# First stage's forward transforms as three products of high and low parts, a pair's transform behind the next pair's star products

### What does this kernel compute?

```python
xp = jnp.einsum('bhwc,mc->bhwm', xc, w_pw1)
xp = star_scale * jnp.square(jax.nn.relu(xp)) + star_bias          # "star"
xf = jnp.fft.rfft2(xp, axes=(1, 2), norm='ortho')                  # forward transform
weight = jnp.einsum('bfc,hwf->bhwc', routeing, cw)                 # routeing: softmax of a small conv net on x
spatial_weight = jnp.einsum('bfc,hwf->bhwc', spatial_routeing, spatial_weights)
xs = jnp.fft.irfft2(xf * weight, s=(H, W), axes=(1, 2), norm='ortho')
out = xp * spatial_weight + xs
out = jnp.einsum('bhwm,dm->bhwd', out, w_pw2)
...
# then LayerNorm, top 2 of 8 experts per token, silu(x w1) * (x w3) w2, weighted sum
```

### Which lines change?

The forward transform takes `fold` and its matrix as high and low float32r parts, in three products for each parity. ScalarE makes the high part of `fold` (`fold_high`), VectorE the low one (`fold_low`); the matrix is split once ahead of the loop. In the loop the transform of pair i-1 is issued behind the star products of pair i, and its copy out of PSUM behind VectorE's `star_scale` of pair i. The transforms of the last two pairs move behind the first filters of the second stage, and the wait for all spectra moves from ahead of the second stage to its first `branch`. The scratch for the descriptors of indirect transfers goes from the default, 16384 bytes of a partition, to 8192.

```diff
+        fold_lo = sb("fold_lo", [P, 2, 2, 512], F32R)
+        fold_hi = sb("fold_hi", [P, 2, 512], F32R)
+        fwd_hl = sb("fwd_hl", [P, 2, 2, P], F32R)
...
 # ScalarE
+            def fold_high(i, u):
+                for e in range(2):
+                    act.wait_ge(S["a_fold"], i * 2 + e + 1)
+                    wait_done(act, S["a_dft"], i * 2 + e - 1)
+                    act.activation(fold_hi[:, e, :], fold[u][e], ACT.Copy).then_inc(S["a_fold_hi"], 1)
...
                 if not last(i, PAIRS):
                     image(i + 1, 1 - u)
+                if not deferred(i):
+                    fold_high(i, u)
                 act.wait_ge(S["a_rw2"], i + 1)
...
             act.wait_ge(S["consts_in"], CONSTS)
+            act.activation(flat(fwd_hl[:, 0]), flat(fwd[:]), ACT.Copy).then_inc(S["fwd_hi"], 1)
             pair_loop(act, phase_a)
-
+            fold_high(PAIRS - 2, 0)
             star_relu(PAIRS - 1)
             star_square(PAIRS - 1)
...
             spatial(0)
+            fold_high(PAIRS - 1, 1)
             for i in range(PAIRS):
                 phase_b(i, i % 2)
...
 # TensorE
             def forward(i, u):
                 for e in range(2):
-                    pe.wait_ge(S["a_fold"], i * 2 + e + 1)
+                    pe.wait_ge(S["a_fold_lo"], i * 2 + e + 1)
                     wait_done(pe, S["a_spec"], i * 2 + e - 1)
-                    pe.matmul(ps_x[e][:, :], fwd[:, e, :], fold[u][e], start=True, stop=True).then_inc(S["a_dft"], 1)
+                    parts = (fold_hi[:, e, :], fold_lo[:, u, e, :])
+                    for n, (ws, xs) in enumerate(((0, 0), (1, 0), (0, 1))):
+                        mm = pe.matmul(ps_x[e][:, :], fwd_hl[:, ws, e, :], parts[xs], start=(n == 0), stop=(n == 2))
+                    mm.then_inc(S["a_dft"], 1)
...
             def phase_a(i, u):
                 if not deferred(i):
                     star_matmul(i, u)
+                if not first(i) and not last(i, PAIRS):
+                    forward(i - 1, 1 - u)
                 if last(i, PAIRS):
                     routing(0)
...
                 pe.matmul(ps_r[:, 0:PIX], rwc[:, :], r1[:, :], start=True, stop=True).then_inc(S["a_rw2"], 1)
-                if not deferred(i):
-                    forward(i, u)
             transposes(0, 0)
             pe.wait_ge(S["consts_in"], CONSTS)
             pe.wait_ge(S["wp_lo"], 1)
+            pe.wait_ge(S["fwd_lo"], 1)
             pair_loop(pe, phase_a)
 
-            pe.wait_ge(S["coef_lo"], 2)
-            forward(PAIRS - 2, 0)
             pe.wait_ge(S["a_rsum"], PAIRS)
             routing(1)
...
+                if i == 0:
+                    pe.wait_ge(S["a_spec"], 2 * PAIRS)
+                    pe.wait_ge(S["r_log"], 2)
                 branch(i, u, 0)
...
             filters(0, range(6))
+            pe.wait_ge(S["coef_lo"], 2)
+            forward(PAIRS - 2, 0)
             forward(PAIRS - 1, 1)
-            pe.wait_ge(S["a_spec"], 2 * PAIRS)
-            pe.wait_ge(S["r_log"], 2)
             for i in range(PAIRS):
                 phase_b(i, i % 2)
...
 # VectorE
+            def fold_low(i, u):
+                for e in range(2):
+                    dve.wait_ge(S["a_fold_hi"], i * 2 + e + 1)
+                    dve.tensor_tensor(fold_lo[:, u, e, :], fold[u][e], fold_hi[:, e, :].bitcast(F32), ALU.subtract)\
+                        .then_inc(S["a_fold_lo"], 1)
...
                 if not deferred(i):
                     star_scale(i)
+                if not first(i) and not last(i, PAIRS):
+                    spectrum_copy(i - 1)
...
                 if last(i, PAIRS):
...
+                    star_scale(PAIRS - 2)
                     routing_low(0)
                     coef_low()
-                    star_scale(PAIRS - 2)
...
                 if not last(i, PAIRS):
                     image_low(i + 1, 1 - u)
                 if not deferred(i):
-                    spectrum_copy(i)
+                    fold_low(i, u)
                     dve.wait_ge(S["a_tr"], i + 1)
                     normalise("a", i + 2, u)
...
             image_low(0, 0)
             normalise("a", 1, 1)
+            dve.wait_ge(S["fwd_hi"], 1)
+            dve.tensor_tensor(flat(fwd_hl[:, 1]), flat(fwd[:]), flat(fwd_hl[:, 0]).bitcast(F32), ALU.subtract)\
+                .then_inc(S["fwd_lo"], 1)
             pair_loop(dve, phase_a)
...
             tap_sums(LATE, PAIRS)
-            spectrum_copy(PAIRS - 2)
+            fold_low(PAIRS - 2, 0)
             star_scale(PAIRS - 1)
...
             filter_products(0, 0, 1)
+            fold_low(PAIRS - 1, 1)
+            spectrum_copy(PAIRS - 2)
             spectrum_copy(PAIRS - 1)
...
-    nc = bacc.Bacc("TRN2", target_bir_lowering=False, num_devices=1)
+    nc = bacc.Bacc("TRN2", target_bir_lowering=False, num_devices=1, dynamic_dma_scratch_size=8192)
```

More of the change, by code:

```diff
@@ L272, in metaformer @@
         xgt_hl = sb("xgt_hl", [P, 2, 2, 2 * P], F32R)
+        sb("star_sums", [P, 2, 512])
+        fold_lo = sb("fold_lo", [P, 2, 2, 512], F32R)
+        fold_hi = sb("fold_hi", [P, 2, 512], F32R)
+        fwd_hl = sb("fwd_hl", [P, 2, 2, P], F32R)
         relu_x, sq_x = buf[:, 0:2, :], buf[:, 2:4, :]
@@ L360, in metaformer @@
             "coef_hi coef_lo coef_in a_stats a_aggr a_eps a_rstd a_norm a_tr a_xl wp_in wp_hi wp_lo a_xc a_xp a_pw a_conv a_rw1 a_relu_s "
-            "a_relu_r a_rw2 a_rsum a_rows a_relu a_sq a_star a_fold a_dft a_spec r_cols r_full r_taps r_mm "
+            "a_relu_r a_rw2 a_rsum a_rows a_relu a_sq a_star a_fold a_fold_hi a_fold_lo fwd_hi fwd_lo a_dft a_spec r_cols r_full r_taps r_mm "
             "r_log r_max r_sub r_exp r_sum r_rec r_norm r_hi r_lo r_out0 r_out1 r_rows0 r_rows1 r_rows2 b_w b_sw b_p b_cross b_u b_ud b_y "
```

### What does the profiler show before the change?

The page is one execution under the profiler, slowest core; times in us unless marked ns, Lnnn a source line. Parts: engine busy times, 40 slices in busy tenths (PEclk is TensorE's granted clock), DMA queues, the critical chain, the costliest instruction groups (busy, mean ns, idle before and its releaser), DMA issues.

```text
span 361.7 us, 7488 instructions
## 1 busy us (share of the span) xinstructions
PE 322.8 (89%) x2191; PEld 269.7 (75%) x2191; DVE 241.0 (67%) x810; ACT 171.6 (47%) x349; POOL 222.9 (62%) x257
## 2 busy tenths in 40 slices
PE   1799999999989999999399999999999999998920
PEld 0566666535368888887289899999999999998920
DVE  2477666748667588999977778697554545546744
ACT  2355555444234443356246444457455455556823
POOL 4367444302687877888877475277777777774550
PEclk9999999999999999999879999999999999999985
DMA  7995000003333265824224041223443223329435
GB/s 206 316 201 163 3 0 0 0 2 61 105 89 86 27 147 188 270 55 188 67 67 118 31 113 46 68 83 91 104 113 87 83 80 87 85 70 319 180 106 201
DMA packets 27371, 38.92 MB, mean 108 GB/s; under 512 B 5652, under 2 KB 17576, under 8 KB 26808
## 3 DMA queue, kind: packets, MB, share of 16 engines
q1 hardware_dynamic: 21704, 29.16, 29.4%
q0 software_dynamic: 4320, 8.92, 7.5%
q10 hardware_dynamic: 1312, 0.40, 0.7%
HBM read 22.16 MB, written 13.12 MB: 98 GB/s over the span
## 4 chain that ended last, share of the span: by engine, by line
PE 66%; DVE 10%; DMA 7%; POOL 7%; issue 5%; ACT 3%; SPq 1%; ACTq 1%; POOLq 0%; DVEq 0%
PE psum L1171 18%; PE psum L1155 10%; PE psum L980 8%; PE psum L1148 5%; PE psum L1050 4%; POOL xs_dram L668 4%; PE psum L936 3%; PE psum L927 3%; PE psum L1023 3%; PE psum L951 2%; PE psum L1062 2%; PE psum L1140 2%; DMA T<-in_x 2%; DMA shared<-xs_dram 1%; POOL shared L653 1%
## 5 line engine op out<-in xcount | busy, mean ns | idle before, releaser
L698 POOL DMA_INDIRECT y_dram<-spec,idx_scatter x71 | 68.8, 970 | 28.4 <-issue 18.3
L668 POOL DMA_INDIRECT xs_dram<-images,idx_dispatch x64 | 62.5, 977 | 31.9 <-issue 18.1
L1171 PE MATMUL psum<-RS,xgt_hl 128*128 x142 | 51.6, 363 | 3.6 <-DVE shared L1627 3.1
L863 ACT ACTIVATE shared<-psum 128x384 f32<-128x384 f32 x71 | 34.4, 489 | 39.8 <-PE psum L1171 39.7
L1627 DVE TENSOR_TENSOR shared<-shared,psum 128x384 f32<-128x384 f32 x71 | 38.0, 553 | 20.0 <-ACT shared L863 19.7
L1171 PE MATMUL psum<-w_hi,xgt_hl 128*128 x142 | 48.5, 341 | 0.0
L1171 PE MATMUL psum<-w_lo,xgt_hl 128*128 x142 | 37.5, 345 | 0.0
L1633 DVE COPY spec<-psum 128x256 f32<-128x256 f32 (+1 forms) x36 | 15.1, 420 | 31.6 <-PE psum L1140 26.8
L980 PE MATMUL psum<-xp_s,sp 128*64 128x256 f32 x288 | 33.3, 384 | 0.0
L595 POOL TENSOR_TENSOR buf<-star 128x512 f32<-128x512 f32 (+1 forms) x8 | 10.2, 1274 | 36.6 <-DVE star L1234 36.6
L1171 PEld LDWEIGHTS psum<-RS,xgt_hl 128*128 128x128 f32 x142 | 27.3, 192 | 5.5 <-issue 5.4
(11 more groups left out here) (202 smaller groups left out, 685.8 us busy)
## 6 DMA issues: line engine op xcount, KB each, us to landing
shared<-xs_dram SPq DMA_DIRECT2D x71, 65.0 KB, 1.9
star<-in_w SPq DMA_DIRECT2D x2, 1536.0 KB, 9.5
turned_b<-spec SPq DMA_DIRECT2D x8, 256.0 KB, 4.1
rw<-spec SPq DMA_DIRECT2D x8, 256.0 KB, 3.9
images<-y_dram SPq DMA_DIRECT2D x8, 256.0 KB, 4.3
out<-T SPq DMA_DIRECT2D x8, 256.0 KB, 2.0
spec<-in_w SPq DMA_DIRECT2D x1, 1536.0 KB, 7.3
shared<-in_sp_even SPq DMA_DIRECT2D x1, 1280.0 KB, 14.4
```

What stands on the lines that cost most here:

```text
L668: pool.indirect_dma_start(xs_dram, bass.IndirectOffsetOnAxis(ap=idx_dispatch[:, b, k, t:t + 1], axis=0), XR[:, 2 * b + t // 4, t % 4, :], ...
L698: pool.indirect_dma_start(y_dram, bass.IndirectOffsetOnAxis(ap=idx_scatter[:, j:j + 1], axis=0), yo[:, b * P:b * P + P], None).then_inc(S[ ...
L863: act.activation(silu[j % 2], p_h1[j % 2][:, 0:HID], ACT.Silu).then_inc(S["f_silu"], 1)
L1171: mm = pe.matmul(h[:, 0:HID], xgt[j // 2 % 2][xs][:, j % 2 * P:j % 2 * P + P], w_hl[ws][:, cols], start=(n == 0), stop=(n == 2))
```

### How long did it take before?

| | before |
|---|---|
| time, median of 3 runs | 364.42 us |
| the profiled execution's own time | 363.45 us |
| its span, first to last instruction | 361.7 us |
| mean granted TensorE clock | 0.974 |
| PE busy | 322.8 us (89%) |
| DVE / ACT / POOL busy | 241.0 / 171.6 / 222.9 us |
| PE busy in 46.4 to 55.4, one pair of the first stage | 8.99 of 9.00 us |
| DVE / ACT / POOL busy in it | 5.53 / 4.61 / 4.02 us |

### What was predicted before the run?

First-stage star products were taken to wait for the image's low part, a gap the moved transform no longer fills. 7.0 + 1.9 + 2.3 + 0.6 = 11.8 us of loss gave 376.2 us; predicted 376, range 371 to 380.

### Faster or slower?

New time over old: 1.056, so slower.

The changed kernel takes 384.96 us (median, 383.9 to 385.68) against 364.65 us before (the median of four runs in this comparison), a ratio of 1.056 (95% interval 1.052 to 1.061): 20.3 us slower, where 11.8 were forecast. The range, 371 to 380 us, did not hold it.

The account below looks back on a forecast made before the run.

Parts of the forecast that it names:

- The gap in a pair's step: First stage, pairs 1 to 5: the transform leaves the wait for the low image, adding 1.4 us a period, +7.0 us.
- pair 5's wait: Head of the next step: pair 5's transform waits for image copies, ending about 4.3 us after the transposes, +1.9 us.
- The start: Pair 0's first star products also wait for the low part of the transform's matrix, 13.5 instead of 11.23, +2.3 us.
- The tail: End of first stage: two transforms and four spectra copies move behind the first filters, mostly under other waits, +0.6 us.
- The scratch: Halved scratch for descriptors: priced at nothing, though slower indirect transfers could add a few us.

### Why was the prediction too low?

The main cause of the 20.3 us is where the transforms stand. For the first six pairs this is shown: with their transforms moved back into the gap ahead of the next star products, and high and low parts and three products kept, the kernel took 375.59 us against 384.96, and the periods were 9.0 us again with all the work of the split in them. With the transforms of the last two pairs as before, and nothing else changed, it took 379.13 us; that run took back both their place and their split, so how the cost divides between these two was not measured, but the split has a part in it (2 to 3 us of the stretch, below). With both edits and the early wait taken away the kernel took 365.59 us, and the kernel before 364.57 us beside it (a ratio of 1.002, 0.998 to 1.007), though six pairs still used high and low parts and three products.

- **The gap in a pair's step (forecast 7.0 us, and 1.9 for pair 5's wait): right in mechanism.** The star products start when the low part of the image is there, 2.95 us after the transposes in both kernels. The old transform ran within this wait and cost nothing; the new one stands behind the star products, and TensorE is idle for 1.2 to 1.6 us ahead of the star products of each of the five pairs. Pair 5's transform ended 4.45 us after the transposes of its step, where 4.3 was forecast. Periods are 10.10, 10.37 and 10.36 us where 10.4 was forecast. Moving the transform back alone brought 9.4 us (375.59 us) and periods of 9.01 us. TensorE was 99% busy in these periods before, and yet its work was not what set their length.
- **The clock: not in the sum.** One period took 11.95 us. Its star products and transform took 4.6 us in place of 3.05, at a granted clock of 0.86 over the period, so part of it was at 1.2 GHz and not 2.4; the engine had been idle for 1.56 us ahead of it. From pair 1's star products to pair 6's convolution the stretch grew by 10.5 us (44.8 to 55.3), of which 8.9 were forecast and this is the other 1.6. With the gap filled, the clock stayed at 1.00 there.
- **The start (forecast 2.3 us): right, a little small.** The wait for the matrix's low part moved the first star products from 11.23 to 13.90, 2.67 us. With the wait put off they started at 11.15 and the time fell by 1.5 us.
- **The tail (forecast 0.6 us): the step that failed.** The prediction had the last two pairs' transforms and their copies, moved behind the first filters, lie mostly under other waits. They did not; the stretch from the first filters to the first branch grew from 7.0 to 13.2 us, and with the last two pairs as before it was 7.0 us again and the time 379.13 us. Pair 7's high part has to wait for pair 6's transform, which now stands behind the filters. VectorE's two subtractions then take 3.34 us instead of 1.3, since GpSimd sums spectra at the same time; with GpSimd held back they took 1.37 us, the stretch 10.2 us and the kernel 2.0 us less. Then TensorE, idle for 4.17 us where it was idle for 0.78 before, does the transform in 2.90 us and five filters in 2.40 at a granted clock of 0.51, where about 1.4 and 1.15 (five at 0.23 us) would be the full clock's: some 2.75 us more. The next filters stand behind this transform in TensorE's own order, so they waited too, although the wait for all spectra had been moved behind them.
- **The scratch (forecast nothing): right.** The kernel before with the smaller scratch as its only edit took 364.37 us against 364.57, a ratio of 0.994 to 1.003.
- **Small terms that were left out.** One subtraction in the routing's tap sums took 1.30 us before, beside a GpSimd sum, and 0.20 after, when nothing ran beside it; the stretch between the two routing products is 1.0 us shorter (14.16 to 13.18). Some 1.5 us more were lost behind the first branch, in a part that varied by 4 us between the traces of this study; their cause stays open. By the two traces the 20.4 us of span are then 2.7 (start), 10.5 (loop), -1.0 (between the routing products), 6.2 (tail), 1.5 (behind the branch) and 0.5 in two small pieces.

The Trainium skill, SBUF — State Buffer, section "Who interferes with whom", states that a VectorE instruction with two inputs in SBUF and a GpSimd instruction that reads SBUF exclude each other, as both use a shared port. The runs agree that the two hinder each other: both inputs of the subtraction are in SBUF, and it took 1.67 us on average beside GpSimd's sums and 0.68 without them. That a shared port is the reason, no run here shows.

### What carries over to other kernels?

An engine that is 99% busy can still be waiting for another one's result: look at what ends just ahead of the next step, and if work stands inside that wait, moving it out costs its whole length even when it got shorter. When low parts are split off by subtraction on VectorE, put that subtraction where GpSimd does not read SBUF. And a wait that moves down an engine's order freed nothing here, as something else in that order, a transform, still waited for the same chain.

### What did the runs show of the hardware?

- **Two SBUF inputs beside GpSimd.** The subtraction of 128 x 512 took 0.68 us in the loop and up to 1.74 beside GpSimd's sums. GpSimd's two sums went from 2.5 to 2.94 us.
- **The clock after idle time.** The wait ahead of pair 7's transform was followed by a lower clock in every trace that has this wait, by different amounts. After 4.17 us of idle time in the changed kernel the granted clock was 0.51 over the 5.3 us of the transform and the filters behind it, products of 512 columns at 0.48 us each in place of 0.23. After the same 4.16 us, in the run with only the transforms of the first six pairs moved back, it was 0.62, and the first two products ran at full speed:

```profile
106.99 0.73 PE L953 MATMUL psum<-fold_hi,fwd_hl 128*128 128x512 f32 x2 [4.16 <-DVE spec L1267]
107.52 0.62 PE L953 MATMUL psum<-fold_lo,fwd_hl 128*128 128x512 f32 x1
```

After 2.20 us, with GpSimd held back, the transform began at full speed and the filters behind it were slow (2.59 us for five). So the length of the idle time alone did not set how much was lost. In the loop, with 1.2 to 1.6 us idle ahead of the star products of five pairs, the clock fell in pair 3's period in each of the four traces that left the gap open (0.86 over the period), in one of them also behind the 2 us wait of pair 5's transform (0.82 from the start of pair 6's convolution to the end of that step's products, 79.97 to 86.14), and in no period of pairs 1 to 5 with the gap filled.
